# Reordering the first part of a fused decoder layer: opening, row transposes, K and V chunks, mask words

**Trace summary.** The page is one execution under the profiler, slowest core; times in us unless marked ns, Lnnn a source line. Parts: engine busy times, 40 slices in busy tenths (PEclk is TensorE's granted clock), DMA queues, the critical chain, the costliest instruction groups (busy, mean ns, idle before and its releaser), DMA issues.

```text
span 387.5 us, 6337 instructions
## 1 busy us (share of the span) xinstructions
PE 318.4 (82%) x2280; PEld 285.2 (74%) x2280; DVE 287.0 (74%) x654; ACT 186.6 (48%) x359; POOL 195.7 (50%) x249
## 2 busy tenths in 40 slices
PE   1988994995998999999999982113699999999991
PEld 1767783783657999999999871002699999999991
DVE  1579799553687898888888845877577799799850
ACT  2648752343554645765764642344034567462330
POOL 3657886662022366788788773300605326523333
PEclk9999997998999999999999997555599999999997
DMA  7930000000000032332432436100236668703222
GB/s 249 405 138 3 1 2 0 0 0 2 1 2 2 14 123 89 117 122 75 131 123 79 125 136 213 74 1 0 82 109 151 225 168 232 185 21 55 29 27 27
DMA packets 24046, 34.27 MB, mean 88 GB/s; under 512 B 1784, under 2 KB 20560, under 8 KB 23888
## 3 DMA queue, kind: packets, MB, share of 16 engines
q1 hardware_dynamic: 20112, 29.36, 22.1%
q0 software_dynamic: 3072, 4.20, 6.2%
q10 hardware_dynamic: 832, 0.32, 0.4%
HBM read 27.58 MB, written 6.29 MB: 87 GB/s over the span
## 4 chain that ended last, share of the span: by engine, by line
PE 75%; DVE 14%; issue 3%; ACT 2%; DMA 2%; POOL 1%; SPq 0%; DVEq 0%; POOLq 0%
PE bank L900 12%; PE bank L902 12%; PE bank L901 12%; PE bank L728 4%; PE q_banks L901 4%; PE q_banks L900 4%; PE q_banks L902 4%; PE bank L921 4%; PE bank L744 3%; PE q_banks L710 3%; DVE flags_all L1240 2%; PE bank L867 2%; PE bank L1397 2%; DMA wva<-in_L_attn_v_weight 2%; PE bank L757 1%
## 5 line engine op out<-in xcount | busy, mean ns | idle before, releaser
L1512 POOL DMA_INDIRECT out_x<-ybuf,idx x16 | 26.5, 1656 | 61.7 <-DVE ybuf L1531 59.6
L1025 POOL TENSOR_TENSOR prob<-prob,rsum 128x1024 f32<-128x1024 f32 x16 | 30.5, 1906 | 18.7 <-DVE rsum L1117 17.2
L900 PE MATMUL bank<-H_hi,PT_hi 128*128 128x256 f32 x128 | 36.3, 284 | 1.7 <-DVE PT_lo L1094 1.7
L900 PE MATMUL bank<-W_hi,h_hi 128*128 128x256 f32 x128 | 37.2, 291 | 0.0
L902 PE MATMUL bank<-H_hi,PT_lo 128*128 128x256 f32 x128 | 36.2, 283 | 0.0
L901 PE MATMUL bank<-H_lo,PT_hi 128*128 128x256 f32 x128 | 36.2, 283 | 0.0
L901 PE MATMUL bank<-W_lo,h_hi 128*128 128x256 f32 x128 | 36.2, 283 | 0.0
L902 PE MATMUL bank<-W_hi,h_lo 128*128 128x256 f32 x128 | 36.2, 283 | 0.0
L1470 ACT ACTIVATE hbuf<-bank,b_cols 128x256 f32<-128x256 f32 x32 | 13.4, 472 | 42.2 <-PE bank L902 42.2
L1493 POOL DMA_INDIRECT xg<-xn_rows,idx x16 | 18.2, 1138 | 29.4 <-DVE idx L1554 24.3
L1009 ACT ACTIVATE prob<-prob 128x1024 f32<-128x1024 f32 x16 | 16.9, 1059 | 33.4 <-DVE prob L1138 33.4
(11 more groups left out here) (271 smaller groups left out, 1064.4 us busy)
## 6 DMA issues: line engine op xcount, KB each, us to landing
W_raw<-in_L_ffn_W SPq DMA_DIRECT2D x16, 1024.0 KB, 5.6
X<-in_x SPq DMA_DIRECT2D x4, 512.0 KB, 7.8
xn_rows<-xn SPq DMA_DIRECT2D x16, 128.0 KB, 1.7
out_x<-X SPq DMA_DIRECT2D x4, 512.0 KB, 3.8
Wq<-in_L_xattn_Wq SPq DMA_DIRECT2D x1, 1024.0 KB, 10.6
Wk<-in_L_xattn_Wk SPq DMA_DIRECT2D x1, 1024.0 KB, 13.5
Wv<-in_L_xattn_Wv SPq DMA_DIRECT2D x1, 1024.0 KB, 12.8
Wo<-in_L_xattn_Wo SPq DMA_DIRECT2D x1, 1024.0 KB, 14.4
```

The costliest lines, as they stand in the source:

```text
L900: t.matmul(out_ps, hi, rhs_hi, start=first, stop=False)
L1025: g.tensor_tensor(prob[:, s], prob[:, s], rsum[:, s].unsqueeze(2).to_broadcast([P, HX, CK]), ALU.mult).then_inc(prob_ready, 1)
L1512: g.indirect_dma_start(out_flat, bass.IndirectOffsetOnAxis(ap=idx[:, e, h:h + 1], axis=0), ybuf[:, h], None, bounds_check=ROWS - 1, oob_is ...
```

**Starting point.**

- median of 3 runs: 389.78 us (388.47 to 392.29)
- the profiled execution's own time: 389.34 us
- its span in the trace: 387.5 us
- TensorE matmul busy: 318.4 us (82%)
- VectorE busy: 287.0 us (74%)
- ScalarE busy: 186.6 us (48%)
- GpSimd busy: 195.7 us (50%)
- chain that ended last, by engine: TensorE 75%, VectorE 14%, issue 3%, ScalarE 2%, DMA 2%
- DMA: 34.27 MB, mean 88 GB/s

**Task.**

```python
x = x + attn(layernorm(x))           # 16 heads of 16; over the axis of length 4
#   q = x Wq_a ; logits = -|q_t - q_s|^2 / sqrt(16) ; w = softmax over s
#   out = ((w @ (x Wq_a Wq_a^T / sqrt(16))) Wv_a) out_w^T + out_b
x = x + xattn(layernorm(x), ctx)     # 16 heads of 64; k, v from ctx (4 x 64 x 256)
x = x + ffn(layernorm(x))            # 8 experts, each takes its top 256 rows (by softmax of x Ws + bs)
#   h = gelu(x_in W1 + b1) ; out = (h W2 + b2) * route value, scatter-added
```

**Change tried.** Opening: 26 products of the identity with itself, which nothing reads, go to TensorE (`WARM_UP`); the first batch's row transposes and q product move ahead of the products of the attention weights; three of the first batch's four normalisations go from ScalarE to VectorE; the four loads of x move ahead of most weights. Later, the row transposes of a batch come a batch earlier, KV of a chunk comes before G of the chunk before in the last part, and VectorE's calls are set in a new order, with the mask words before the third `add_residual`. The second buffer of differences no longer shares memory with `Wq`. The list of bank turns (not shown) follows TensorE's new order.

```diff
-             ("wqa", [P, MC, D], F32), ("wva", [P, MC, D], F32),
-             ("owa", [P, MC, D], F32), ("owT", [P, MC, D], F32), ("Nw", [P, MC, D], F32),
+             ("wqa", [P, MC, D], F32), ("dif1", [P, NP, D], F32),
+             ("owT", [P, MC, D], F32), ("Nw", [P, MC, D], F32),
...
-        dif = [dif0[:], Wq[:].rearrange("p a n -> p (a n)")[:, 0:NP * D].rearrange("p (a n) -> p a n", a=NP)]
-
+        wva, owa, ctx_sb = (dif1[:, 2 * i:2 * i + 2] for i in range(3))
+
+        dif = [dif0[:], dif1[:]]
...
             load_x(0)
             sp.dma_start(wqa[:], wq_s).then_inc(ld["wqa"], 16)
-            sp.dma_start(ctx_sb[:], ctx_rows).then_inc(ld["ctx"], 16)
-            sp.dma_start(owa[:], ow_s).then_inc(ld["attw"], 16)
-            sp.dma_start(wva[:], wv_s).then_inc(ld["attw"], 16)
             load_x(1)
+            sp.dma_start(ctx_sb, ctx_rows).then_inc(ld["ctx"], 16)
+            sp.dma_start(owa, ow_s).then_inc(ld["attw"], 16)
+            sp.dma_start(wva, wv_s).then_inc(ld["attw"], 16)
             load_x(2)
+            load_x(3)
             sp.dma_start(Wq[:], chunked(A["L0_xattn_Wq"])).then_inc(ld["wq"], 16)
-            load_x(3)
             sp.dma_start(Wk[:], chunked(A["L0_xattn_Wk"])).then_inc(ld["wk"], 16)
...
+            power = Order(pool, powers)
...
-                order(g.tensor_tensor(rstd[:, tiles], rstd[:, tiles], neg_half[:, 0:k], ALU.pow))
+                power(g.tensor_tensor(rstd[:, tiles], rstd[:, tiles], neg_half[:, 0:k], ALU.pow))
...
-            normalise(0)
+            normalise(0, (0,))
             act.dma_start(bo_bc[:], row_broadcast(A["L0_xattn_bo"], D)).then_inc(ld["small"], 16)
             act.dma_start(bs_bc[:], row_broadcast(A["L0_ffn_bs"], E)).then_inc(ld["small"], 16)
             act.dma_start(ws_sb[:], chunked(A["L0_ffn_Ws"])).then_inc(ld["small"], 16)
             act.wait_ge(ld_x[0], 16)
+            xnT_evac(0)
             ps = bank_full(act, "ctxT")
             a.activation(ctxT[:], v3(ps[:], MC), ACT.Copy).then_inc(ctxT_ready, 1)
+            q_evac(0, 0)
+            normalise(1, (0, 1))
+            q_evac(0, 1)
+            normalise(1, (2, 3))
             ps = bank_full(act, "owT")
             a.activation(owT[:], v3(ps[:], MC), ACT.Copy).then_inc(owT_ready, 1)
-            xnT_evac(0)
-            normalise(1)
-            q_evac(0)
+            squares(0)
+            xnT_evac(1)
             ps = bank_full(act, "cols")
+            a.activation(WqT[:, :, D - 1], ps[:, 0:NC], ACT.Copy).then_inc(bq_placed, 1)
             a.activation(bias_cols[:], ps[:, 0:3 * NC], ACT.Copy).then_inc(cols_ready, 1)
             a.activation(b1_cols[:], ps[:, 32:32 + E * FC], ACT.Copy).then_inc(cols_ready, 1)
+
+            act.wait_ge(bq_placed, 1)
+            act.wait_ge(cols_ready, 2)
+            weights_of(0)
+            normalise(2)
+            q_evac(1)
             ps = bank_full(act, "N")
             a.activation(Nw[:], v3(ps[:], MC), ACT.Copy).then_inc(Nw_ready, 1)
-            squares(0)
-            xnT_evac(1)
-            weights_of(0)
-            q_evac(1)
-            normalise(2)
+            squares(1)
             KV_evac(0)
-            squares(1)
             xnT_evac(2)
+            normalise(3)
+            weights_of(1)
+            xnT_evac(3)
+            q_evac(2)
             G_evac(0)
-            weights_of(1)
+            mixT_evac(0)
+            squares(2)
             KV_evac(1)
-            q_evac(2)
-            mixT_evac(0)
             G_evac(1)
-            normalise(3)
-            squares(2)
-            xnT_evac(3)
             weights_of(2)
-            KV_evac(2)
             q_evac(3)
             mixT_evac(1)
+            squares(3)
+            KV_evac(2)
             G_evac(2)
-            squares(3)
             weights_of(3)
             KV_evac(3)
+            mixT_evac(2)
             G_evac(3)
-            mixT_evac(2)
             KV_evac(4)
             G_evac(4)
             KV_evac(5)
+            mixT_evac(3)
             G_evac(5)
             KV_evac(6)
-            mixT_evac(3)
+            KV_evac(7)
             G_evac(6)
-            KV_evac(7)
             G_evac(7)
...
-                if s == 1:
-                    bank_full(dve, "WqT3")
...
-            for j in range(NJ):
+            dve.wait_ge(ld_x[0], 16)
+            statistics(0, var1_ready)
+            dve.wait_ge(powers, 1)
+            for t in range(1, T):
+                i = t * NJ
+                v.tensor_scalar(xn1[:, t], X[:, i], mv[:, i, 0:1], rstd[:, i:i + 1], ALU.subtract,
+                                ALU.mult).then_inc(xn1_ready, 1)
+            for j in range(1, NJ):
                 dve.wait_ge(ld_x[j], 16)
                 statistics(j, var1_ready)
-                if j == 1:
-                    dve.wait_ge(mask_ready, 1)
-                    ps = bank_full(dve, "MT")
-                    v.tensor_tensor(MTs[:], v3(ps[:, 0:MC * P], MC), mask16[:].unsqueeze(1).to_broadcast([P, MC, P]),
-                                    ALU.mult).then_inc(MT_ready, 1)
             differences(0)
-            dve.wait_ge(cols_ready, 1)
-            v.tensor_copy(WqT[:, :, D - 1], bias_cols[:, 0:NC]).then_inc(bq_placed, 1)
+            dve.wait_ge(mask_ready, 1)
+            ps = bank_full(dve, "MT")
+            v.tensor_tensor(MTs[:], v3(ps[:, 0:MC * P], MC), mask16[:].unsqueeze(1).to_broadcast([P, MC, P]),
+                            ALU.mult).then_inc(MT_ready, 1)
+            distances(0)
             WqT_evac(0)
-            distances(0)
-            WqT_evac(1)
             weigh(0)
             differences(1)
+            WqT_evac(1)
             WqT_evac(2)
-            WqT_evac(3)
             distances(1)
             scale(0)
-            low_parts(0)
+            WqT_evac(3)
             weigh(1)
             differences(2)
-            add_residual(0)
+            low_parts(0)
             distances(2)
             scale(1)
-            low_parts(1)
+            add_residual(0)
             weigh(2)
             differences(3)
-            statistics2(0)
+            low_parts(1)
             distances(3)
             scale(2)
+            add_residual(1)
+            weigh(3)
             low_parts(2)
-            weigh(3)
-            add_residual(1)
+            statistics2(0)
+            dve.wait_ge(consts_ready, 1)
+            v.memset(masks[:, 0:1], ((1 << NBITS) - 1) ^ ((1 << LOW_BITS) - 1))
+            v.memset(masks[:, 1:2], (1 << LOW_BITS) - 1).then_inc(ones_ready, 1)
+            add_residual(2)
+            scale(3)
             low_parts(3)
             statistics2(1)
-            add_residual(2)
-            scale(3)
             low_parts(4)
             statistics2(2)
             low_parts(5)
+            add_residual(3)
             low_parts(6)
-            add_residual(3)
+            statistics2(3)
             low_parts(7)
-            statistics2(3)
-            dve.wait_ge(consts_ready, 1)
-            v.memset(masks[:, 0:1], ((1 << NBITS) - 1) ^ ((1 << LOW_BITS) - 1))
-            v.memset(masks[:, 1:2], (1 << LOW_BITS) - 1).then_inc(ones_ready, 1)
+
+        WARM_UP = 26
...
             pe.wait_ge(ident_ready, 1)
+
+            for _ in range(WARM_UP):
+                t.matmul(banks[7][:, 0:P], ident[:], ident[:], start=True, stop=True)
+            xn_transpose(0)
             pe.wait_ge(ld["ctx"], 16)
             ps = bank_free("ctxT")
             for m in range(MC):
                     o = m * CB * CK + k * P
                     mm = t.transpose(ps[:, o:o + P], ctx_sb[:, k, m * P:(m + 1) * P], ident[:])
             filled(mm, "ctxT")
+            pe.wait_ge(ld["wqa"], 16)
+            q_product(0)
             pe.wait_ge(ld["attw"], 32)
             ps = bank_free("owT")
             for m in range(MC):
                 for k in range(MC):
                     mm = t.transpose(ps[:, m * D + k * P:m * D + (k + 1) * P], owa[:, k, m * P:(m + 1) * P], ident[:])
             filled(mm, "owT")
-            pe.wait_ge(ld["wqa"], 16)
             ps = bank_free("MT")
             for m in range(MC):
                 for k in range(MC):
                     s = slice(m * P, (m + 1) * P)
                     mm = t.matmul(ps[:, s], wva[:, k, s], wqa[:, k, s], start=k == 0, stop=k == MC - 1)
             filled(mm, "MT")
-            xn_transpose(0)
-            q_product(0)
+            xn_transpose(1)
             pe.wait_ge(ld["cols"], 64)
             ps = bank_free("cols")
             t.transpose(ps[:, 0:3 * NC], bias_raw[:], ident[0:3 * NC, 0:3 * NC])
             filled(t.transpose(ps[:, 32:32 + E * FC], b1_raw[:], ident[0:E * FC, 0:E * FC]), "cols")
             pe.wait_ge(ld["wq"], 16)
             WqT_transpose(0)
+            q_product(1)
             WqT_transpose(1)
             pe.wait_ge(MT_ready, 1)
             pe.wait_ge(owT_ready, 1)
             for m in range(MC):
                 mm = t.matmul(ps[:, m * D:(m + 1) * D], MTs[:, m], owT[:, m], start=True, stop=True)
```

(48 more changed lines are left out.)

**Effect.** New time over old: 0.9685, so faster.

The changed kernel takes 378.24 us (median of 4 runs, 376.13 to 379.14) against 390.12 us before (4 runs beside them); the ratio is 0.9685, 95% interval 0.962 to 0.975, which is 11.9 us. The profiled execution took 379.14 us, with a span of 377.3 us.

The account below looks back on a forecast made before the run. The prediction took TensorE to bound most of the first 93.5 us, with VectorE close behind. Opening 4.5 + hand-over 3.5 + middle 2 = 10 us, and 389.8 - 10 = 379.8 us, range 373.5 to 386.

Parts of the forecast that it names:

- The opening: Start of first part: fast first q product 2.2 us, earlier transposes and shared normalising 2.5 us; term 4.5 us.
- The hand-over: First to second part: sooner masks remove wait and slow products, 5.5 us, less remaining statistics and copies; counted 3.5 us.
- The middle: Wait at 63 us and slow stretch behind it: VectorE's chain starting sooner and transposes ahead return some 2 us.
- The way to the other side: First part: VectorE delayed, about 6 us of new waits eat the opening's 4.5; 391.5 us; slower by over 1%: 0.05.

Follow-up runs that it names:

- the first experiments: The first four variants: opening alone, opening and masks with the old middle, masks last, no unread products; the kernel before beside them took 388.51 us.
- the last ones: The fifth variant, the changed kernel with the old opening, 381.67 us; the kernel before beside it took 389.82 us.

**Why the prediction came out right, point by point.**

The forecast was 379.8 us, the sum of three terms of 4.5, 3.5 and 2 us; the kernel takes 378.24, in the range and 1.6 us under. The main cause of the measured 11.9 us is that TensorE no longer stands idle, and then works at the lower clock, in three places of the first part. Each was put back alone, with the rest as in the changed kernel: the hand-over to the second part costs 4.7 us (382.95 us with the mask words set last), the old lists and layout of the middle 4.2 us (382.39 us), the old opening 3.4 us (381.67 us).

These are differences between sessions; measured each beside the kernel before, the three are 7.0, 6.9 and 4.3 us. So each place is shown, but its size only to 2 or 3 us. That the three add up to the 11.9 us is not shown: they sum to 12.3 us one way and to 18.2 the other, and what one is worth depends on what else was changed. Taken in the other order, from the kernel before, the opening alone brought nothing (388.62 against 388.51 us), the sooner masks on top of it 6.2 us, and the new middle the rest. That the forecast's sum came so close is in part luck: its term for the opening was too large, the two others too small.

- **The opening, forecast 4.5 us.** In the first pair of traces, one of each kernel, the first differences begin 4.7 us sooner, which fits; but a part of this was one execution's chance. The forecast took 2.2 us from a first q product of 5.65 us beside a second of 3.45, for TensorE's lower speed, and a second trace of the unchanged kernel had 3.72 us for the first too. Without the unread products the changed kernel loses only 1.4 us, within the spread of its runs (3.6 us measured beside the kernel before), and its first differences come 1.3 us later. The whole opening is worth 3.4 us under the new lists. The opening alone on the old lists left the time where it was, though its trace had the cross attention start 3.7 and 1.5 us sooner than the two traces of before. Why none of that reached the median is not settled; the interval still allows 1.2 us. The waits behind it, 3.8 us for the masks and 3.1 us in the middle, were all there at their old size.
- **The hand-over, forecast 3.5 us.** The mechanism was right, the term too small: 4.7 us or more. TensorE's wait for the mask words (3.8 us before, 4.14 us with the masks put back last) and the slow products behind it (5.30 to 6.39 us instead of 3.67) went. The forecast took 2 us off for copies and statistics that remain; only 0.8 us of waiting remained, for the low part of G.
- **The middle, forecast "some 2 us, no more, since VectorE is nearly full".** This step was wrong, though the time came out in the range: it measured 4.2 us or more. VectorE was late, but not full. The forecast read 9.22 busy us of 10 in one window; a second trace of the unchanged kernel has 6.57 us in the same window, beside the same 3.1 us wait of TensorE, and from the first differences to the last product of G VectorE is busy 53.6 of 69.0 us. The order of the lists held TensorE: with the opening and the masks new and the middle old, ScalarE's copy of K stood behind a call that waited 3.70 us for VectorE, and a bank of the mix transposes was freed only after VectorE's `weigh`; TensorE waited 2.05 and 3.07 us and then ran at a granted clock of 0.50 for 4 us. Under the new lists VectorE has nearly the same work (52.6 us, in 64.5) and neither wait is left; 1.4 us twice for GpSimd's sums took their place. Which of the moved calls does it was not tried.
- **What the sum left out.** The cross attention started 13.9 us sooner in the first pair of traces and the end came 10.2 us sooner. The stretch from the first scores to the end, in which no call was moved, has 284.6 and 287.1 us in two traces of the kernel before, 288.2 us in that of the changed one, and 285.6 to 287.7 us in five variants, in no order with the start. Of the 3.7 us, 1.5 are a dip of the clock that only the changed kernel's trace has, 1.1 a later return of the clock in the experts' part, and 1.6, less 0.5 behind it, a cast on VectorE that was short only in the first trace of before. One trace of each kernel could not have told the gain to better than about 3 us.
- **The way to the other side** (new waits for VectorE in the middle, 391.5 us; its terms give 391.3) did not come about.

**What to carry to other kernels.**

Where an engine is busy nine tenths of a window beside an idle TensorE, read its load over the whole stage, and look at what stands ahead of the awaited call in that engine's list, before concluding that its load is the limit: here moving calls, with one buffer given its own memory, was worth 4.2 us or more with nearly the same work. A flag for the next stage that is set as the last thing of a list costs its wait and the slow stretch behind the wait; set it as early as its own inputs allow. Before a term is taken from one slow product in one trace, ask whether the clock made it slow, and take a second trace of the same kernel. Variants that are to be compared with each other are best run beside each other: here the kernel before alone moved by 1.6 us between sessions.

**What the runs showed of the hardware.**

- The moment at which TensorE reaches its full speed in the opening differs between executions of one kernel: the same 16 products took 5.65 us in one trace and 3.72 in another. The record of the granted clock starts, at the full level, 18.4 us into the first of these traces, in the midst of the 16 products (14.44 to 20.09 us), and 13.1 us into the second, ahead of them (13.70 us); in the changed kernel's it starts at 6.2 us. The views print 1.00 for the time without a record, so that TensorE was at the lower level there is read from the products' durations: where the record shows the lower level, in the changed kernel with the old opening, such a product took 5.38 us. The Trainium skill, "TensorE: Matmul & The Clock Gate", section "Part 1: The HAM clock gate", says that the array is at the lower rate until activity releases it and that the number of slow matmuls at the start varies from run to run. These two traces agree, by the durations of 5.65 and 3.72 us.
- The mean granted clock of a run does not tell its time. Beside the first experiments, runs of the unchanged kernel with 0.924 took 385.4 to 387.3 us, those with 0.909 to 0.913 took 389.8 to 391.1 us; but beside the last ones two runs with 0.925 took 389.35 and 390.85 us, and its two traces have spans of 387.5 us with 0.925 and 387.8 us with 0.913. Most of the lower level lies where the experts' rows are chosen and TensorE has little work: 44.4 us of it in the one trace, 51.2 in the other.
- TensorE kept its speed over an idle 2.05 us (granted clock 1.00 and 1.13 us for G behind it, as elsewhere) and had lost it after the 3.07 us soon after (0.50), and after 3.80 and 4.14 us, which delayed the products of V and Wo (5.36 and 6.39 us instead of 3.67).
- One cast on VectorE (128x128, int32 to float32) took 0.22 us by itself, and 1.16 to 2.31 us in the seven traces in which GpSimd wrote an iota of 128x2048 (2.48 us) at the same time; in each of these it ended within 0.1 us of the iota's end. The iota waits for x to be stored (3.6 us from issue to landing in the changed kernel's trace, 4.7 in the first of before), so where that transfer lands, beside how far VectorE is by then, sets which cast meets it.
